# GpSimd's first gather of a pair tile in AND waits for a landed transpose in place of a split

## What was changed

The first gather of tile n >= 2 of a block waited until tile n - 2, which lies in the same buffer, had been split. It now waits until the DMA transpose of that tile has landed, on the semaphore that this transpose raises. For tiles 0 and 1 nothing changes.

```diff
                 def begin(n):
-                    hold(taken, i * R_AND + (R0_AND + (PAIR_AT[n - ROWS] + 1 if n >= ROWS else 0)))
+                    if n >= ROWS:
+                        r = PAIR_AT[n - ROWS]
+                        hold(emptied_by(r), i * uses(r) + uses_to(r))
+                    else:
+                        hold(taken, i * R_AND + R0_AND)
                     table_rows(pair_rows, n % ROWS, *place(n))
```

## The program it belongs to

```python
e = stack([tbl_f[ids[:, f]] for f in range(8)], axis=1)      # 2048 x 8 x 1024
t = tanh(relu(e[:, not_idx] @ Wn1 + bn1) @ Wn2 + bn2)
iv = e.at[:, not_idx].set(t)
def pair_fuse(pairs, W1, b1, W2, b2):
    v = concatenate([iv[:, pairs[:, 0]], iv[:, pairs[:, 1]]], axis=-1)
    return relu(v @ W1 + b1) @ W2 + b2
z = (pair_fuse(and_pairs, ...).sum(1) + pair_fuse(or_pairs, ...).sum(1) + rest) / count
y = relu(relu(concatenate([z, dense_ctx], 1) @ W_top1 + b_top1) @ W_top2 + b_top2) @ W_top3
```

## The kernel as it stood

| | |
|---|---|
| median of 3 runs | 2104.41 us (2094.72 to 2112.14) |
| profiled execution | 2104.11 us, span 2102.3 us |
| TensorE (PE) busy | 2068.1 us, 98% |
| VectorE (DVE) busy | 1025.9 us, 49% |
| ScalarE (ACT) busy | 535.3 us, 25% |
| GpSimd (POOL) busy | 624.1 us, 30% |
| granted TensorE clock | 0.996 |

### Profiler output for the unedited kernel

How to read it: one execution, slowest core, us unless ns; L and a number is a source line. 1 busy time by engine, 2 the same in 40 slices (tenths; PEclk the granted TensorE clock), 3 DMA queues, 4 the chain that set the end, 5 groups by cost and what they waited for, 6 DMA issues and landing times. The chain is left out here.

```text
span 2102.3 us, 25735 instructions
## 1 busy us (share of the span) xinstructions
PE 2068.1 (98%) x9184; PEld 928.7 (44%) x9184; DVE 1025.9 (49%) x1322; ACT 535.3 (25%) x634; POOL 624.1 (30%) x602
## 2 busy tenths in 40 slices
PE   8999999999999999999999998999999999999999
PEld 3444444444444444444444443444444444444444
DVE  7776756746756543565458446535551211112112
ACT  2642323323323231211222122113112212112121
POOL 0112133222322314544645355345431110101101
PEclk9999999999999999999999999999999999999999
DMA  8377576586575797783877388557966531715406
GB/s 345 100 202 221 151 240 201 178 259 176 191 221 163 222 234 218 171 183 105 187 139 187 93 158 159 93 130 155 216 202 204 115 100 43 151 40 101 111 23 107
DMA packets 417167, 341.29 MB, mean 162 GB/s; under 512 B 363560, under 2 KB 363944, under 8 KB 409148
## 3 DMA queue, kind: packets, MB, share of 16 engines
q1 hardware_dynamic: 333180, 169.43, 34.9%
q0 software_dynamic: 78336, 146.97, 24.4%
q10 hardware_dynamic: 5568, 23.76, 3.0%
HBM read 348.26 MB, written 50.43 MB: 190 GB/s over the span
## 5 line engine op out<-in xcount | busy, mean ns | idle before, releaser
L696 PE MATMUL mm<-X,W 128*128 128x512 f16 x5952 | 1293.0, 380 | 13.8 <-DMA X<-halves 10.1
L696 PEld LDWEIGHTS mm<-X,W 128*128 128x128 f16 x5952 | 582.7, 98 | 723.4 <-issue 18.2
L696 PE MATMUL mm<-W,Hb 128*128 128x512 f16 x1536 | 335.0, 380 | 3.0 <-DVE Hb L1395 3.0
L491 POOL DMA_INDIRECT rows<-in_table,stage x135 | 149.0, 1104 | 452.7 <-DVE X L1344 159.5
L1395 DVE TENSOR_TENSOR Hb<-tmp,Hb 128x512 f16<-128x512 f32 x128 | 88.3, 690 | 330.4 <-ACT tmp L1090 278.8
L696 PEld LDWEIGHTS mm<-W,Hb 128*128 128x128 f16 x1536 | 150.4, 98 | 186.3 <-DVE Hb L1395 4.5
L696 PE MATMUL mm<-Hb,Fw 128*128 128x512 f16 x768 | 171.2, 382 | 4.2 <-DVE Hb L1603 4.1
L1413 DVE SCALAR_TENSOR_TENSOR Wt<-rows,few,Wt 128x1024 f32<-128x1024 f32 x80 | 102.7, 1283 | 108.2 <-DMA rows<-in_table,stage 104.5
L491 POOL DMA_INDIRECT side<-in_table,stage x102 | 110.3, 1081 | 118.3 <-issue 97.2
L1413 DVE SCALAR_TENSOR_TENSOR Wt<-side,few,Wt 128x1024 f32<-128x1024 f32 x80 | 102.8, 1284 | 53.5 <-DMA side<-in_table,stage 40.5
L710 PE MATMUL mm<-Wt,X 128*128 128x512 f32 x256 | 114.1, 607 | 9.7 <-DMA X<-in_w2ta 7.5
(11 more groups left out here) (195 smaller groups left out, 1477.4 us busy)
## 6 DMA issues: line engine op xcount, KB each, us to landing
X<-in_pair_w SPq DMA_DIRECT2D x16, 1024.0 KB, 8.4
pair_split<-X SPq DMA_DIRECT2D x16, 1024.0 KB
t_rows<-acc ACTq DMA_DIRECT2D x32, 512.0 KB
W<-pair_split SPq DMA_DIRECT2D x16, 1024.0 KB, 8.3
W<-in_wn SPq DMA_DIRECT2D x2, 4096.0 KB, 18.7
Wt<-b_row POOLq DMA_DIRECT2D x16, 512.0 KB, 5.4
rem_split<-rows SPq DMA_DIRECT2D x12, 512.0 KB, 5.7
X<-in_w2ta SPq DMA_DIRECT2D x8, 512.0 KB, 10.8
```

The costliest lines, as they stand in the source:

```text
L491: return pool.indirect_dma_start(dst, None, source, bass.IndirectOffsetOnAxis(ap=index, axis=0), bounds_check=bound, oob_is_err=False)
L696: last = pe.matmul(bank, a(pa), b(pb), start=(n == 0), stop=(n == 3 * len(pairs) - 1 and not more))
```

## Measured

| | before | changed |
|---|---|---|
| median | 2108.27 us (2094.72 to 2121.76, 4 runs) | 2161.04 us (2152.68 to 2166.99, 4 runs) |
| profiled execution's span | 2102.3 us | 2150.9 us |
| TensorE busy | 2068.1 us, 98% | 2071.7 us, 96% |
| GpSimd busy | 624.1 us | 602.3 us |

What follows compares the result with a forecast made beforehand. The prediction took TensorE (98% busy) to bound the kernel: 2 us a link, 4 to 6 us a block's first half, some 3.5 us reaching TensorE in each of four blocks, 14 us in all; 2118 us, range 2098 to 2145.

Steps and rivals of the forecast that it cites:

- this chain: In AND, first half of a block: gather, fresh gather, split, next gather into the same buffer; sets when the second pair starts.
- the odd tiles: In AND's pair tiles: claimed to have more room, because GpSimd reaches their gathers later; no size given.
- the largest chance: Whole kernel: time within 1% of before, chance 0.58; slower by over 1% had 0.37, faster by over 1% 0.05.
- The size of a link: Tiles 2, 4, 6 in a block's first half: each link expected to lose 2 us, 4 to 6 us in all.
- the middle case: Pair tile's DMA transpose in AND: lands 7.3 us after its issue, taken as each link's loss at most.
- These two terms: Each link at tiles 2, 4, 6: up to 7.3 us lost to the transpose, 3 to 5 us back from gathers.
- The step from the chain to TensorE: First half of each block: of 4 to 6 us, some 3.5 us reaches TensorE, 14 us over four blocks.
- The second half should cost little: Second half of a block: paced by TensorE's groups, so the new wait should cost little there; no size given.
- The ring of four banks: Second half of a block: four banks taken as room for TensorE's groups, so little cost there.
- what was held to be hidden: At tile 7, whose split waits for a transpose already: part of the 4 to 6 us a block would not show.
- The other side: Gathers and transposes no longer collide, the 10.23 us transpose lands in about 5 us, each block gains 3 us: 2093 us.

## Review

### Why the prediction was wrong

**The main cause.** The change put a landed transpose into a chain that had no slack. In AND, TensorE cannot go on with a block's second pair until eight pair tiles are transposed, and these come in two buffers, so tiles 0, 2, 4 and 6 follow each other: two gathers, a split, then the next gather into the same buffer. With the change that next gather also waits for the transpose. Over the four blocks the mean time from tile 0's split to tile 7's rose from 61.2 to 70.8 us, and TensorE's wait for the transposed tiles from 10.1 to 45.7 us in all. With the new wait at tiles 2, 4 and 6 alone the kernel already took 1.65% longer (ratio 1.0131 to 1.0200), with it at tiles 2 to 7 1.60%, out of the 2.77% of the whole change. With it at tiles 8 to 15 alone it took 0.91% longer.

**The place and the direction were right.** The prediction named this chain, said that it had almost no slack, took tiles 2, 4 and 6 as its links and held the odd tiles to have room. The runs bear this out. It said 2118 us with a range up to 2145 us, and gave a time within 1% of before the largest chance; measured were 2161.04 us.

**The size of a link was too small.** The prediction took 2 us a link, from a transpose of 7.3 us in the middle case less 3 to 5 us that the gathers would gain by no longer colliding with transposes. These two terms alone leave 2.3 to 4.3 us, so 2 us was below them. Measured from tile 0's split to tile 6's, three links took 50.0 us before and 60.6 us after, 3.5 us each. In the mean of the twelve links of four blocks the next gather left 6.4 us later and 2.9 us came back between it and its tile's split: both terms were about right, and their difference lies where they put it. The transposes that the links wait for took about 6.9 us in the mean (an estimate from the timelines) but were very uneven: in the third block tile 0's took 4.46 us, and tile 2's took 10.42 us with the odd tile's second gather and two gathers of the summed rest (embeddings that are only added up) going out around it. The Trainium skill (DMA: Bandwidth & Descriptors, "Issuing engines are not separate DMA queues") says that DMAs started by ScalarE, SyncE or GpSimd run on the same 16 DMA engines and interleave. The trace agrees as far as two instances go: 10.42 us in company, 4.46 us with less of it.

**The step from the chain to TensorE was wrong.** The prediction let 4 to 6 us a block shrink to 3.5, since tile 7's split waits for a transpose already. From tile 6's split to tile 7's it took 11.2 us before and 10.2 us after, so 1.0 us was hidden. The other 9.6 us a block went through: 35.6 us more of waiting in four blocks is 8.9 us each. Block by block the time from tile 0's split to tile 7's grew by 9.4, 10.4, 11.1 and 7.4 us, and TensorE's wait by 9.4, 9.6, 8.5 and 8.1 us, also in the first two blocks, where it had not waited for these tiles before. Nor did TensorE set the pace alone. A block took about 193 us (61.2 us from tile 0's split to tile 7's, the first half; 119.7 us from there to the block's last split, the second half; 12.2 us from the last split to the next block's first), and its matmuls need only about 186.5 us (18 times the 10.36 us that the chain of work shows for 48 matmuls: sixteen groups for the pairs and 96 matmuls for the top). The 193 us hold the splits' own waits for TensorE too, so this sum by itself does not show which of the two is the longer loop; the waits block by block do.

**"The second half should cost little" was wrong.** With the wait at tiles 8 to 15 alone that half grew by 7.4 us a block (tile 7's split to tile 15's alone from 79.1 to 86.7 us), and TensorE's wait for Hb, which its top product reads, rose from 4.1 to 27.6 us. The ring of four banks lets TensorE run ahead of late splits, but in the order of ScalarE's and VectorE's work the last group's Hb comes after the splits of tile 15 and of a tile of the rest, and the top product needs it. In the first block of that run ScalarE stood idle for 12.03 us before tile 15's split at 957.78, and TensorE then waited 2.73 and 6.64 us for Hb. In the whole change this half grew by 3.0 us a block in the mean, by 8.8 and 4.2 us in the first two blocks and not at all in the last two. The likely reason, not tested by itself, is that the late start of the second pair leaves it more room: with the wait in the first half alone it shrank, from 119.7 to 117.8 us.

**The sum, repaired.** 9.6 + 3.0 us a block, four blocks: 50 us, against 48.6 us between the spans. The prediction had 3.5 us and nothing: 14 us. Of the 36 us between them, 18 us are the size of the links (10.6 us a block in place of 6), 6 us are what was held to be hidden (1.0 us a block in place of 2.5), and 12 us are the second half.

**The other side did not come.** The prediction's way to a faster kernel was that transposes and gathers no longer collide. They did collide less: the median of the transposes out of the second buffer of halves fell from 7.1 to 4.5 us, and a link took 2.9 us less from its gather to the next split. But each link first waited 6.4 us longer for its gather, more than came back.

**What stays open.** In the third block GpSimd issued nothing from 1248.8 to 1259.17 us, while it waited for the transpose of tile 2, and the two gathers of the rest that follow in the program went out only then, at 1260.47 and 1261.97. The Trainium skill (DMA: Bandwidth & Descriptors, "Anatomy of one DMA — SWDGE (gpsimd) path") says that DMA engines don't wait on semaphores: the wait is on the sequencer that issues. The trace agrees: the 10.4 us without an issue are on GpSimd. With the rest's gathers moved ahead of the held gather in the first six steps, the first half took 65.4 us in place of 70.8, but the kernel's ratio, 1.0209 (1.0104 to 1.0314), does not part it from the changed kernel's 1.0277 (1.0239 to 1.0316). So how the loss of a link divides between the held gather itself and the work held or running around it is not settled.

### What to carry to other kernels

A wait that a later instruction has to make anyway is not free when it is moved ahead: before the change a tile's split waited for the same transpose, but two gathers ran meanwhile. Find the loop that carries data from one use of a buffer to the next, and see whether the busiest engine waits at its end in any turn; here TensorE did in two of four blocks, and a block took 193 us against 186.5 us of TensorE's work, so there was little room for a delay. And price a DMA in such a loop by the instances that stand in it, not by the median of its kind: the twelve in the links took about 4.4 to 12.4 us, 6.9 in the mean, against medians of 4.5 and 5.6 us.

### What the runs showed that was not expected

- Holding gathers back shortened the median landing of the transposes (7.1 to 4.5 us for those out of the second buffer of halves), and the kernel still lost 2.8%.
- After each long wait TensorE's first matmuls ran at the lower clock (granted 0.50 from 1309.8 to 1314 us), 1.5 to 2.7 us more for the 360 matmuls behind each of the four waits.
- The order of GpSimd's issues alone is worth as much as the change: with the old wait and only the rest's two gathers moved ahead of the pair tile's first gather in each step, the kernel took 2157.14 us, ratio 1.0279 (1.0195 to 1.0363). In that order the wait for the transpose added little to the first half (64.9 us against 64.8; 64.4 against 62.8 without the second block).
